# Router and FFN chains beside the first attention in shorter pieces, later FFN units and sorted rows, experts' rows built after the first stage

### Which function is being tuned?

```python
x = layernorm(x + attn0(x))   # per row: 16 heads of 8, two softmaxes over 4+4 dims, a1 - lam * a2, RMS norm, wo
x = layernorm(x + ffn0(x))    # fp4 (blocks of 16) quantised x, w_gate, w_up (352), silu(gate) * up, quantised, w_down
x = layernorm(x + attn1(x))   # 16 query and 4 key heads of 64, rotary, causal softmax, Wo
x = layernorm(x + moe1(x))    # router over 8 experts, top 1; layernorm, W1[e] (128x512), relu, W2[e], times the gate
```

### What does the change do?

The slots of the FFN's hidden turns and down projections move by six; the router's and the FFN's quantising chains on VectorE are cut into smaller pieces on more slots (the token placement is three pieces at (2,3), (3,1), (3,3), before one piece at (1,2)); the sorted rows are turned at (5,0), (5,2), (6,0), before (3,2), (3,3), (4,0); the experts' units start at slot 25 instead of 17 and are spread over 35 slots instead of 43. The first pass of the quantiser (a maximum and a product over the powers of two) goes from GpSimd to VectorE. The nine DMAs that build `expert_rows` have a semaphore of their own and are issued at the end of SyncE's turn r = -1, after `load_terms(1)` and ahead of the rows of maxima of `overlap(0)`. The loads of Wq, Wk and their biases come behind the first row's terms. `WEIGHTS_AFTER` and the order of SyncE's work inside `overlap` are not changed.

```diff
-HID_TURN = {(5, 0): 0, (6, 0): 1, (7, 0): 2, (8, 0): 3}
+HID_TURN = {(6, 2): 0, (7, 2): 1, (8, 2): 2, (9, 2): 3}
-DOWN = {(5, 2): 0, (6, 2): 1, (7, 2): 2, (8, 2): 3}
-DOWN_KEEP = {(5, 3): 0, (6, 3): 1, (7, 3): 2, (8, 3): 3}
+DOWN = {(7, 0): 0, (8, 0): 1, (9, 0): 2, (10, 0): 3}
+DOWN_KEEP = {(7, 1): 0, (8, 1): 1, (9, 1): 2, (10, 1): 3}
-SORTED_TURN = {(3, 2): 0, (3, 3): 1, (4, 0): 2}
+SORTED_TURN = {(5, 0): 0, (5, 2): 1, (6, 0): 2}
-    _at = 17 + 43 * _n // (2 * NTILE)
+    _at = 25 + 35 * _n // (2 * NTILE)
...
-                (expert_rows[:, :, 0:FF1], W1),
...
+            expert_loads = [(expert_rows[:, :, 0:FF1], W1)]
...
-            for dst, src in qk_loads:
-                sp.dma_start(dst, src, allow_slow_non_contiguous=True).then_inc(qk_in, 16)
             n_loads[:] = [len(ffn_loads), len(qk_loads), len(loads)]
             store_parts(0)
             load_terms(0)
+            for dst, src in qk_loads:
+                sp.dma_start(dst, src, allow_slow_non_contiguous=True).then_inc(qk_in, 16)
...
                     load_terms(r + 2)
                     fetch_again(r + 2)
+                if r == -1:
+                    for dst, src in expert_loads:
+                        sp.dma_start(dst, src, allow_slow_non_contiguous=True).then_inc(experts_in, 16)
...
-                step(pool.tensor_scalar(c, c, 1.0, 1.5 * 2.0 ** 22, ALU.max, ALU.mult))
-                yield
-                settle()
...
+            def shifts(c):
+                return dve.tensor_scalar(c, c, 1.0, 1.5 * 2.0 ** 22, ALU.max, ALU.mult)
...
-                if (s, c) == (1, 2):
+                if (s, c) == (2, 1):
                     scale(XP, ZC, mvC, stC, stdC, 3 * i + 2, lnC)
-                    place_tokens(i)
-                if (s, c) == (1, 3):
+                if (s, c) in ((2, 3), (3, 1), (3, 3)):
+                    place_tokens(i, 2 * s + c // 2 - 5)
+                if (s, c) == (4, 1):
...
-                if (s, c) in ((1, 2), (1, 3)):
+                if (s, c) in ((2, 2), (3, 0)):
                     settle()
-                    ins = powers(part(ha, c - 2), part(hc, c - 2))
-                    if c == 2:
+                    step(powers(part(ha, s - 2), part(hc, s - 2)))
+                if (s, c) in ((3, 2), (4, 0)):
+                    settle()
+                    ins = shifts(part(hc, s - 3))
+                    if s == 3:
                         step(ins)
                     else:
                         ins.then_inc(hs_ready, 1)
...
-                if (s, c) == (10, 0):
+                if (s, c) == (14, 2):
                     pe.wait_ge(lnB, 2 * r + 2)
+                    if r + 1 < BATCH:
+                        pe.wait_ge(o0_kept, NG * (r + 1) + 6)
                     transpose_tiles(X, 7, x_turned)
```

More of the change, by code:

```diff
@@ L82 @@
 LEAD_V = {32: ((-4, 3), (-3, 0), (-3, 1)), 33: ((-3, 2), (-3, 3)), 34: ((-2, 0), (-2, 1)), 35: ((-2, 2), (-2, 3))}
-HID_TURN = {(5, 0): 0, (6, 0): 1, (7, 0): 2, (8, 0): 3}
-HID_KEEP = {(5, 1): 0, (6, 1): 1, (7, 1): 2, (8, 1): 3}
-DOWN = {(5, 2): 0, (6, 2): 1, (7, 2): 2, (8, 2): 3}
-DOWN_KEEP = {(5, 3): 0, (6, 3): 1, (7, 3): 2, (8, 3): 3}
+HID_TURN = {(6, 2): 0, (7, 2): 1, (8, 2): 2, (9, 2): 3}
+HID_KEEP = {(6, 3): 0, (7, 3): 1, (8, 3): 2, (9, 3): 3}
+DOWN = {(7, 0): 0, (8, 0): 1, (9, 0): 2, (10, 0): 3}
+DOWN_KEEP = {(7, 1): 0, (8, 1): 1, (9, 1): 2, (10, 1): 3}
 AV_PARTS = {}
@@ L116, in expert_banks @@
     return (5, 6, 6) if not alone(i) else (2 * (j % 2), 2 * (j % 2) + 1, 5 + j % 2)
+RB = 5
 WEIGHTS_AFTER = {1: (0, 1, 2), 2: (3, 4, 5), 3: (6, 7, 8), 5: (9,), 6: (10,)}
@@ L290, in build @@
         first_in, ffn_in, qk_in, weights_in = sem("first_in"), sem("ffn_in"), sem("qk_in"), sem("weights_in")
+        experts_in = sem("experts_in")
         setup_act, setup_pe, setup_dve, setup_pool = sem("setup_act"), sem("setup_pe"), sem("setup_dve"), sem("setup_pool")
@@ L366, in _ @@
             ]
+            expert_loads = [(expert_rows[:, :, 0:FF1], W1)]
             for c in range(FF1 // P):
-                loads.append((expert_rows[:, :, FF1 + E * c:FF1 + E * (c + 1)], W2.rearrange("e (c p) d -> c e p d", p=P)[c]))
-                loads.append((expert_rows[:, :, WROW - FF1 // P + c:WROW - FF1 // P + c + 1],
-                              b1.rearrange("e (c p a) -> c e p a", p=P, a=1)[c]))
+                expert_loads.append((expert_rows[:, :, FF1 + E * c:FF1 + E * (c + 1)], W2.rearrange("e (c p) d -> c e p d", p=P)[c]))
+                expert_loads.append((expert_rows[:, :, WROW - FF1 // P + c:WROW - FF1 // P + c + 1],
+                                     b1.rearrange("e (c p a) -> c e p a", p=P, a=1)[c]))
             bq_rows = bq.rearrange("(c p) -> p c", p=P)
@@ L468, in _ @@
                     sp.wait_ge(weights_in, 16 * n_loads[2])
+                    sp.wait_ge(experts_in, 16 * len(expert_loads))
                 overlap(r)
@@ L589, in overlap @@
                         next(rounds)
+                    if hidden and g == 3:
                         next(rounds)
@@ L594, in turn @@
             def turn(k, nx, v, rounds):
-                if k < BATCH and 25 <= v < 29:
-                    if v == 25:
+                if k < BATCH and 26 <= v < 29:
+                    if v == 26:
                         pool.wait_ge(xs_ready, k + 1)
@@ L763, in powers, with place_tokens @@
                 return dve.tensor_scalar(c.bitcast(U32), a.bitcast(U32), EXPONENT, None, ALU.bitwise_and)
-            def place_tokens(i):
-                count = ps[:, 5, NT * NE + NT * NE:NT * NE + NT * NE + NE]
-                ranks = ps[:, 5, NT * NE:2 * NT * NE].rearrange("p (t n) -> p t n", t=NT)
+            def place_tokens(i, piece):
+                count = ps[:, RB, NT * NE + NT * NE:NT * NE + NT * NE + NE]
+                ranks = ps[:, RB, NT * NE:2 * NT * NE].rearrange("p (t n) -> p t n", t=NT)
                 over = route[:, 0:NE * NT].rearrange("p (e m) -> p e m", e=NE)
@@ L772, in place_tokens @@
                 along = lambda t, n: t.rearrange("p (a n) -> p a n", a=1).broadcast_to([P, n, NE])
[L773 to L787, removed]
+                if piece == 0:
+                    dve.wait_ge(ranks_ready, i + 1)
+                    step(dve.tensor_tensor(over, count.rearrange("p (e a) -> p e a", a=1).broadcast_to([P, NE, NT]),
+                                           full_at.rearrange("p (a m) -> p a m", a=1).broadcast_to([P, NE, NT]), ALU.is_gt)); settle()
+                    step(dve.tensor_reduce(n_tiles, over, AX, ALU.add)); settle()
+                    step(dve.tensor_tensor(under, along(n_tiles, NE), tiles_under, ALU.mult)); settle()
+                    step(dve.tensor_reduce(base, under, AX, ALU.add))
+                elif piece == 1:
+                    settle()
+                    step(dve.tensor_tensor(rank_at, ranks, along(base, NT), ALU.add)); settle()
+                    step(dve.tensor_tensor(rank_at, rank_at, OH, ALU.mult)); settle()
+                    step(dve.tensor_reduce(slot_f, rank_at, AX, ALU.add)); settle()
+                    dve.tensor_copy(slot, slot_f).then_inc(slots_ready, 1)
+                else:
+                    settle()
+                    step(dve.scalar_tensor_tensor(ends, n_tiles, float(P), base, ALU.mult, ALU.add)); settle()
+                    step(dve.tensor_tensor(past, along(ends, NTILE), tile_at.rearrange("p (t a) -> p t a", a=1).broadcast_to([P, NTILE, NE]),
+                                           ALU.is_le)); settle()
+                    step(dve.tensor_reduce(tile_f, past, AX, ALU.add)); settle()
+                    dve.tensor_scalar(tile_expert, tile_f, NE - 1.0, None, ALU.min).then_inc(tiles_ready, 1)
@@ L795, in experts_stream @@
                     dve.tensor_tensor(ZC[:, :, :], X[:, :, :], tiles(5), ALU.add).then_inc(att1_sum, 1)
+                if (s, c) == (-1, 1):
                     dve.wait_ge(att1_sum, i + 1)
@@ L801, in experts_stream @@
                     scale(ZC, XP, mvC, stC, stdC, 3 * i + 1, lnC)
-                if (s, c) == (0, 2):
+                if (s, c) == (0, 1):
                     dve.wait_ge(xc_turned, i + 1)
-                    dve.tensor_copy(xTC[:, :], ps[:, 5, :]).then_inc(xTC_ready, 1)
+                    dve.tensor_copy(xTC[:, :], ps[:, RB, :]).then_inc(xTC_ready, 1)
+                if (s, c) == (0, 3):
                     centre(XP, bnC, mvC, varC)
-                if (s, c) == (1, 0):
+                if (s, c) == (1, 1):
                     dve.wait_ge(logits_ready, i + 1)
-                    step(dve.tensor_tensor(L, ps[:, 5, 0:NT * NE].rearrange("p (t n) -> p t n", t=NT), every(br_sb[:, :]), ALU.add)); settle()
+                    step(dve.tensor_tensor(L, ps[:, RB, 0:NT * NE].rearrange("p (t n) -> p t n", t=NT), every(br_sb[:, :]), ALU.add)); settle()
                     step(dve.tensor_reduce(top, L, AX, ALU.max)); settle()
                     step(dve.tensor_tensor(IS, L, each(top), ALU.is_equal))
```

(59 more changed lines are left out.)

### Where does the old version spend its time?

How to read it: one execution, slowest core, us unless ns; L and a number is a source line. 1 busy time by engine, 2 the same in 40 slices (tenths; PEclk the granted TensorE clock), 3 DMA queues, 4 the chain that set the end, 5 groups by cost and what they waited for, 6 DMA issues and landing times. The chain is left out here.

```text
span 1362.3 us, 20051 instructions
## 1 busy us (share of the span) xinstructions
PE 1040.2 (76%) x7121; PEld 538.4 (40%) x7121; DVE 778.9 (57%) x1809; ACT 646.9 (47%) x1581; POOL 451.1 (33%) x520
## 2 busy tenths in 40 slices
PE   2458837788998867789889866889888836799845
PEld 1012321233455432444445441444445526445534
DVE  4458447774777566463677656564487541376431
ACT  1057712577266233577266423577347513246414
POOL 3000020400677203200477503200376622278411
PEclk7569965789999665889999875799999967899957
DMA  5710030000012003100103002200100014100042
GB/s 140 188 30 3 10 101 0 2 2 10 1 47 55 0 1 122 49 17 23 40 1 102 1 1 77 94 18 17 38 1 1 1 56 144 37 1 1 1 168 68
DMA packets 54305, 56.83 MB, mean 42 GB/s; under 512 B 13688, under 2 KB 46016, under 8 KB 53440
## 3 DMA queue, kind: packets, MB, share of 16 engines
q1 hardware_dynamic: 53184, 53.47, 13.6%
q0 software_dynamic: 1024, 2.10, 0.5%
HBM read 43.16 MB, written 16.20 MB: 44 GB/s over the span
## 5 line engine op out<-in xcount | busy, mean ns | idle before, releaser
L895 DVE TENSOR_REDUCE mx<-ps 128x1 f32<-128x512 f32 x512 | 323.7, 684 | 156.5 <-PE ps L1410 153.4
L1160 ACT ACTIVATE PROB<-ps 128x512 f32<-128x512 f32 x512 | 276.1, 600 | 196.3 <-PE ps L1435 193.7
L538 POOL TENSOR_SCALAR PROB<-PROB,rsum 128x128 f32<-128x128 f32 (+3 forms) x224 | 229.0, 1035 | 62.0 <-DVE rsum L1023 61.6
L1202 ACT ACTIVATE PROB<-ps,mx 128x128 f32<-128x128 f32 (+3 forms) x256 | 133.1, 526 | 156.5 <-DVE mx L1018 154.3
L1410 PE MATMUL ps<-kst,qst 24*128 24x512 bf16 x512 | 170.0, 478 | 39.8 <-DVE mx L895 25.7
L1435 PE MATMUL ps<-qst,kst 27*128 27x512 bf16 x512 | 143.4, 445 | 53.5 <-DMA qst<-mrow 31.1
L519 POOL CAST mparts<-mx 128x16 bf16<-128x16 f32 x32 | 6.3, 197 | 526.7 <-DVE mx L895 526.7
L1452 PE MATMUL ps<-PROB,v 128*32 128x256 f32 x2048 | 175.4, 434 | 3.0 <-ACT OREG L1169 2.7
L1018 DVE TENSOR_REDUCE mx<-ps 128x1 f32<-128x128 f32 (+3 forms) x256 | 113.1, 483 | 72.9 <-PE ps L1497 72.9
L1514 PE MATMUL ps<-cst,PROB 128*128 128x128 f32 x640 | 114.1, 301 | 32.5 <-POOL PROB L538 11.4
L1494 PE MATMUL ps<-MREG,QREG 64*128 64x384 f32 (+3 forms) x512 | 107.4, 497 | 0.0
(11 more groups left out here) (210 smaller groups left out, 1376.8 us busy)
## 6 DMA issues: line engine op xcount, KB each, us to landing
wexp<-expert_rows SPq DMA_DIRECT2D x44, 514.0 KB, 4.8
qk_terms<-RREG SPq DMA_DIRECT2D x48, 128.0 KB, 2.1
kst<-qk_terms SPq DMA_DIRECT2D x16, 192.0 KB
qst<-qk_terms SPq DMA_DIRECT2D x16, 192.0 KB
RREG<-sorted_x SPq DMA_DIRECT2D x4, 704.0 KB, 4.7
sorted_y<-RREG SPq DMA_DIRECT2D x4, 704.0 KB, 3.9
expert_rows<-in_L_ffn_W_dram SPq DMA_DIRECT2D x1, 2048.0 KB
expert_rows<-in_L_ffn_W_dram SPq DMA_DIRECT2D x4, 512.0 KB
```

The lines of the kernel that those rows point to most:

```text
L538: pool.tensor_scalar(tile, tile, rsum1[:, 2 * v + half:2 * v + half + 1], None, ALU.mult).then_inc(scaled1, 1)
L895: dve.tensor_reduce(mx0[:, ga % 2, col:col + 1], ps[:, max_banks[MAX_SLOT[n] % len(max_banks)], :], AX, ALU.max, negate=True).then_inc(slo ...
L1160: act.activation(prob0[:, s % 2, q % 4, q % 8 // 4], ps[:, s0_banks[q % len(s0_banks)], :], ACT.Exp, scale=float(HD0) ** -0.5).then_inc(ex ...
L1202: act.activation(prob1[:, half, at:at + w], ps[:, a1_bank(v, half), 0:w], ACT.Exp, bias=mx1[:, col:col + 1], accum_out=sum1[:, col:col + 1 ...
```

### How fast was the old version?

| | |
|---|---|
| median of 3 runs | 1362.13 us (1359.47 to 1363.06) |
| profiled execution, its own time | 1364.12 us |
| span of its profile | 1362.3 us |
| mean granted TensorE clock | 0.823 of full speed |
| PE busy | 1040.2 us (76%) |
| DVE busy | 778.9 us (57%) |
| ACT busy | 646.9 us (47%) |
| POOL busy | 451.1 us (33%) |

### Did it help?

The kernel now needs 3.0% less time.

The changed kernel takes 1320.78 us (median of 4 runs, 1317.04 to 1324.41) against 1362.6 us for the kernel before in the same comparison: ratio 0.9697, 95% interval 0.9661 to 0.9733, so 3.0% faster, some 42 us. Its profiled execution has a span of 1322.6 us.

What follows compares the result with a forecast made beforehand. The prediction took slot order as the bound: an engine whose next item isn't ready stops the first attention behind it. Its terms, 22 - 2 + 8 + 12 + 2 = 42 us, led from 1362 to 1320 us, range 1300 to 1338.

Steps and rivals of the forecast that it cites:

- The start: First stage: TensorE's 23.67 us wait for the first maxima row falls to about a microsecond, gaining 22 us, all on the path.
- the table's new place: Table DMAs now fall between 192 and about 228 us, where the next maxima row is wanted at 225: 2 us charged.
- `overlap(0)`, forecast 8 us: Maxima drop from 29 to 17 in 20 us at the first hidden turn; GpSimd's shorter chain and later slots remove it.
- `overlap(1)` and `overlap(2)`, forecast 15 us less 9: Per stage, about 15 us of TensorE waits go and 9 us are charged for a new wait: each stage gains 6.
- a new wait: SyncE waits for the placement's last piece at (3,3), issues three weight loads, then (4,0)'s maxima row: 9 us per stage.
- four waits: TensorE in `overlap(1)`: 5.05 us for sorted rows, 4.93 quantiser, 2.78 long VectorE pieces, one more that size; about 15 us.
- Nothing charged for the denser second half: In `overlap(1)` and `overlap(2)`, the denser experts were taken to cost nothing.
- `overlap(3)`: This stage was to gain 2 us from GpSimd.
- The strongest rival: Maxima rows queue 25 us in each of three stages, later FFN collides with experts: 1370 us; held unlikely, slower 0.02.

### Why the prediction of 1320 us held, and which of its terms did not

The time fell from 1362.6 to 1320.78 us, as forecast (1320), but some terms of the sum were off and made up for one another. The main cause is that engines no longer stand before an item that isn't ready on their ordered list. About 13 us come from moving the DMAs that build the experts' table, which no longer stand ahead of the first maxima row. (A maxima row carries the row maxima of the first attention through three small DMAs to TensorE.) About 27 us come from the rest of the change, above all the shorter pieces and later slots. Shown by runs: with the table's DMAs moved alone the kernel took 1349.01 us, with everything but that move 1334.11 us, against 1362.28 us before. Of the 27 us about 15 belong to the FFN's six later slots: the changed kernel with these alone put back took 1335.7 us (1329.26 to 1342.1).

In what follows `overlap(r)` is the stage with the first attention of batch row r+1, beside it the FFN of row r and the experts of row r-1, and the start is all that lies before `overlap(0)`. Lengths of stages are from one profiled execution of each kernel.

- **The start, forecast 22 us less 2 for the table's new place: mis-sized.** The prediction took the removed wait as gained in full, as VectorE is full of maxima behind it. The wait itself fell from 23.67 to 1.66 us, as forecast. But both comparisons that isolate this part give 13 us in the median, not 20 (1362.28 to 1349.01, and 1334.11 to 1320.78). In the profiles 17.0 us reach the end of the start. Between the first score tiles and that end 5.0 us were lost (117.7 us before, 122.7 after), and TensorE was busy 6.6 us longer there (88.3 and 94.9 us) with the same work: 86.5 us became 89.1 as the granted clock went from 0.91 to 0.86, and the next 56 matmul instructions took 5.3 us at full clock before and 7.7 us at 0.63 after. Whether the change causes this lower clock is open. The kernel with the FFN's later slots put back has the same start as the changed one and took 118.6 us for the same stretch.
- **The table's new place, charged 2 us: charged too low.** The first maxima row of `overlap(0)` waits 6.56 us behind the table, where 1.62 stood before, and the stage took 139.4 us with the table's DMAs in it and 135.5 without. I had put the end of these DMAs at the right place: SyncE came to the row 2.1 us after it was made. What I had left out is that the row's own three DMAs then took 4.63 us to issue, where they took 1.80 us in the same stage without the table.
- **`overlap(0)`, forecast 8 us: right.** The prediction read a drop of the maxima, from 29 to 17 in 20 us, as a wait for the quantiser at the FFN's first hidden turn. With the table out of the way this stage fell from 143.9 to 135.5 us, 8.4 us, at much the same clock (0.74 and 0.75). In the 40 us around that spot VectorE now makes 25 and 30 maxima per 20 us, where it made 29 and 17. That the FFN's six later slots do this, and not the shorter chain on GpSimd alone, is shown by the kernel with only these slots put back: TensorE waits 6.45 us for the quantiser again, and its stage is 9.0 us longer, part of it at a lower clock (0.73 instead of 0.77).
- **`overlap(1)` and `overlap(2)`, forecast 15 us less 9 for a new wait: the net right, both terms too small.** Each stage fell by 7.2 and 6.4 us, 6 forecast. The new wait is real and was named with its cause: SyncE stood before the last piece of the token placement and then before three weights of 514 KB, while the maxima row lay ready. It measured 12.89 and 12.04 us instead of 9. With that row issued ahead of the weights the kernel took 1301.6 us, 19 us less, and the stages 157.1 and 156.9 us. So without that wait the pieces and later slots give 17 us (174.0 less 157.1, 173.9 less 156.9), where I had counted 15 from four waits. I had left out smaller ones: all waits of TensorE above 1.2 us in `overlap(1)` add up to 26.1 us before and to 10.0 us in that kernel. The new wait took back 10 of the 17 per stage.
- **Nothing charged for the denser second half: borne out only in sum.** The experts' units are packed into 35 slots instead of 43 and the FFN ends later, yet the stages with the new wait removed are 17 us shorter with both. A cost of a few microseconds hidden in that number is not excluded.
- **`overlap(3)`, which has no first attention in it, forecast 2 us:** 86.7 us became 83.2, 3.5 us less. No run isolates it.
- **Not forecast at all:** the second attention's three stages between them moved by -6.0, +3.4 and +0.9 us, though the change puts nothing of weight into them. The end of the first of them shows the clock in it: 39.4 us (447.0 to 486.4) at a granted clock of 0.70 before, 35.4 us (423.5 to 458.9) at 0.81 after. The three nearly cancel here, which the forecast had no reason to count on.
- **The strongest rival, 25 us of waiting for a maxima row in each of three stages and 1370 us in all, didn't come.** These waits measured 6.56, 12.89 and 12.04 us.

So the forecast of 42 us (the medians lie 41.8 us apart, the spans of the two profiles 39.7) was met by luck as well as by mechanism: the start gave 5 us less than its 22 and the table's new place took more than its 2, while `overlap(3)` and the second attention's stages gave 3 us that had not been counted.

The Trainium skill, DMA: Bandwidth & Descriptors, section "Queues, rings and completion order", states that each DMA engine takes the descriptors of a ring in order. The trace agrees: the same three small transfers of a maxima row reach TensorE 3.0 us after the start of their issue on an idle queue (55.29 to 58.25) and 6.7 us after it behind weights and sorted rows (506.83 to 513.53). These 3.7 us are about what the forecast of 9 us for the new wait was short of.

What stays open: how the gain of 17 us in each of `overlap(1)` and `overlap(2)` divides between the placement in three pieces, the FFN's quantising in pieces, its first pass on VectorE and the later sorted rows. Only the FFN's later units were isolated. The loads of Wq and Wk behind the first row's terms gave nothing at the start: TensorE's first score tiles for the maxima began at 33.93 us instead of 41.20, but VectorE now stood before the biases, as it prepares Wq ahead of the maxima in its order (its timeline in the changed kernel), and the first maxima row was copied out at 55.05 us before and 55.06 us after.

```profile
39.20 0.69 DVE L709 TENSOR_SCALAR wq_sb<-wq_sb 128x1024 f32<-128x1024 f32 x1 [13.81 <-DMA bqk<-in_L_attn_bk_dram]
```

### What carries over to other kernels?

When one queue serves several streams, look at the order in which its owner waits, not only at the bytes: three transfers of 4 KB that were ready waited 10.5 us because their issuer stood before another stream's semaphore and then issued that stream's transfers, and putting them first in each stage was worth 19 us of 1321. When a producer is moved to later slots, move the queue's wait for it as well. And price a wait by the progress of the bound stream around it (maxima per 20 us), as a removed wait may be given back in part at the next place that was only just in time.

### What did the runs show of the hardware?

The spread between executions goes with TensorE's granted clock. Executions of the kernel before lay between 1352.69 us (granted clock 0.831) and 1368.22 us (0.820), 1.1% apart with the same program. The profiled execution of the kernel with the table moved alone was the fastest of its eleven, 1341.97 us at 0.832, where the median is 1349.01; against the median before it would have given 20 us for the table's move instead of 13. Two stretches of the start show the same inside a kernel: the one from the first score tiles on and, right behind it, one with the same 56 instructions of TensorE, in the kernel before and then in the changed one. The number behind the engines' busy times is the granted clock. In the second stretch it is 1.00, which is 2.4 GHz throughout, before, and 0.63, a mixture with 1.2 GHz, after:

```profile
80.20:166.70 86.50, 76.47 (x734) 24.64 (x734) 65.66 (x115) 70.19 (x135) 5.80 (x28) 0.91 0.02 5
166.70:172.00 5.30, 4.10 (x56) 2.43 (x52) 1.17 (x3) 1.10 (x3) 0.00 (x0) 1.00 0.00 0
```

```profile
58.20:147.30 89.10, 78.28 (x733) 24.43 (x733) 66.25 (x115) 70.40 (x135) 5.79 (x28) 0.86 0.02 5
147.30:155.00 7.70, 6.59 (x56) 2.92 (x48) 0.61 (x2) 0.97 (x2) 0.00 (x0) 0.63 0.00 0
```

The Trainium skill, TensorE: Matmul & The Clock Gate, "Part 1: The HAM clock gate", states that the array runs at 1.2 GHz by default and at 2.4 GHz once it is busy; the granted clock of these rows fits two such levels. Why the second stretch fell below full clock with much the same work ahead of it no run here tells.

A pass with two operations over 128x1408 elements took GpSimd 4.98 us (its line 551 in the kernel before, median of four), and the same in two halves on VectorE 0.55 and 0.52 us.

How long an issue occupied SyncE's queue varied with what went before it. A DMA that writes a table of single biases, four bytes each, occupied it for 11.08 us right behind one of 2 MB and one of 512 KB (the row at 179.00); the three later ones of the same kind took 2.14 to 2.58 us, and the first one 4.71 us in the kernel before. The three DMAs of a maxima row took 4.63 us to issue right behind the table and 1.82 us on an idle queue.
